# A graph network's edge stage: every third tile gets its per-edge sum by an indirect load and an accumulating indirect load in place of a gather matmul

### Which function is being tuned?

```python
row, col = (edge_index[0], edge_index[1])
m_in = jnp.concatenate([h[row], h[col]], axis=1)
m = jax.nn.relu(m_in @ msg_W1 + msg_b1) @ msg_W2 + msg_b2
ew = jax.nn.sigmoid(jax.nn.relu(edge_attr @ edge_W1 + edge_b1) @ edge_W2 + edge_b2)
m = m * ew
agg = jax.ops.segment_sum(m, col, num_segments=n)
```

### What was edited?

Tiles 2, 5, 8 and so on to 65 are `FAR`, 22 in all; the other 44 are `NEAR`. A far tile has no gather matmuls, no `add_sources` and no one-hot matrix for the gather: POOL loads its rows of `hA` by an indirect load into one of three buffers `pre`, waits for it, and issues a second indirect load from `hB`, which adds in flight, into the same buffer; ACT reads the sum there. For that, ACT copies `hB` in full into `hB_rows` and stores it in DRAM ahead of the stage, and waits for the store before its first message, whose `m32` buffer lies on the same bytes. Near tiles work as before. The weight sums get matmuls of their own, of two columns, two for each tile, straight from `ewp`, and POOL's per-tile copies go, those of the indices (`src_col`) too; two small operations are added when the sums are read out. The loads of destination indices move to SP. All loops of the stage are unrolled, and each near `gather` is issued ahead of the scatter of the tile two before it.

```diff
+FAR = [n for n in range(TILES) if n % 3 == 2]
+NEAR = [n for n in range(TILES) if n % 3 != 2]
+FAR_BEFORE = [sum(f < n for f in FAR) for n in range(TILES)]
...
-        ewp = r(6144, 2, TILES)
-        msg = r(8448, 2, 2, D + 2)
+        ewp = r(6144, TILES, 2)
+        msg = r(8448, 2, 2, D)
...
+        pre = [tmp[:, 0], tmp[:, 1], g(3840, D)]
+        hB_rows = g(0, NT, D)
...
-            weights(unit("gat1.0"), len(UNITS))
+            weights(unit("gat1.0"), unit("agg1"))
+            def load_indices(n):
+                if n >= 2:
+                    sp.wait_ge(ohg_here, GROUP * (n - 1))
+                dst = d["edges"][1:2, n * GROUP * P:(n + 1) * GROUP * P]
+                sp.dma_start(ixe[:, n % 2], dst.to_broadcast([P, GROUP * P])).then_inc(ixe_here[n % 2], 16)
+            for n in range(2):
+                load_indices(n)
+            weights(unit("agg1"), unit("agg2"))
+            for n in range(2, 2 * STEPS):
+                load_indices(n)
+            weights(unit("agg2"), len(UNITS))
...
-            def load_indices(i, s):
-                reached(pool, ohg_here, i, 6, GROUP * (s - 1))
-                dst = d["edges"][1:2, bass.ds((i * 2 + s) * GROUP * P, GROUP * P)]
-                pool.dma_start(ixe[:, s], dst.to_broadcast([P, GROUP * P])).then_inc(ixe_here[s], 16)
-            def set_sources(i, q):
-                k = q % AHEAD
-                reached(pool, gsum_here, i, 6, q + 1 - AHEAD)
-                pool.tensor_copy(src_col[:, k:k + 1], idx[:, 0, bass.ds(i * 6 + q, 1)]).then_inc(src_set, 1)
-                pool.wait_ge(src_set, i * 6 + (q + 1))
-            def gather_sources(q):
-                k = q % AHEAD
-                pool.indirect_dma_start(hA[:, k], None, d["hA"], bass.IndirectOffsetOnAxis(ap=src_col[:, k:k + 1], axis=0)).then_inc(hA_here[k], 16)
-            def pool_tiles(i, last):
-                for q in range(6):
-                    if q + 2 < 6:
-                        set_sources(i, q + 2)
-                    elif not last:
-                        set_sources(i + 1, q - 4)
-                    reached(pool, scat_done, i, 6, q - 1)
-                    pool.tensor_copy(msg[:, q % 2, :, D:D + 1], ewp[:, :, bass.ds(i * 6 + q, 1)]).then_inc(sew_here, 1)
-                    if q + 2 < 6 or not last:
-                        gather_sources(q + 2)
-                    if q in (1, 4) and not last:
-                        load_indices(i + 1, q // GROUP)
-            for s in range(2):
-                load_indices(0, s)
+            def gather_near(m):
+                if m >= AHEAD:
+                    pool.wait_ge(gsum_here, m - AHEAD + 1)
+                of = bass.IndirectOffsetOnAxis(ap=idx[:, 0, NEAR[m]:NEAR[m] + 1], axis=0)
+                pool.indirect_dma_start(hA[:, m % AHEAD], None, d["hA"], of).then_inc(hA_here[m % AHEAD], 16)
+            def gather_far(p):
+                if p >= AHEAD:
+                    pool.wait_ge(m32_here, 2 * (FAR[p - AHEAD] + 1))
+                of = bass.IndirectOffsetOnAxis(ap=idx[:, 0, FAR[p]:FAR[p] + 1], axis=0)
+                pool.indirect_dma_start(pre[p % AHEAD], None, d["hA"], of).then_inc(pre_here[p % AHEAD], 16)
+            def add_far(p):
+                pool.wait_ge(pre_here[p % AHEAD], 32 * (p // AHEAD) + 16)
+                of = bass.IndirectOffsetOnAxis(ap=idx[:, 1, FAR[p]:FAR[p] + 1], axis=0)
+                pool.indirect_dma_start(pre[p % AHEAD], None, d["hB"], of, compute_op=ALU.add).then_inc(pre_here[p % AHEAD], 16)
             pool.wait_ge(hA_stored, 16)
-            for q in range(2):
-                set_sources(0, q)
-                gather_sources(q)
-            pool.wait_ge(ew_split, 1)
-            pool_tiles(0, False)
-            with pool.Fori(1, STEPS - 1) as i:
-                pool_tiles(i, False)
-            pool_tiles(STEPS - 1, True)
+            for m in range(AHEAD):
+                gather_near(m)
+            for p in range(2):
+                gather_far(p)
+            pool.wait_ge(hB_stored, 16)
+            add_far(0)
+            for p in range(len(FAR)):
+                if p + 1 < len(FAR):
+                    add_far(p + 1)
+                for m in (2 * p + 3, 2 * p + 4):
+                    if m < len(NEAR):
+                        gather_near(m)
+                if p + 2 < len(FAR):
+                    gather_far(p + 2)
...
             for t in range(NT):
-                ins = act.activation(two(hB[:, t, 0]), rows(job("msgB"), t), ACT.Copy)
-                if t == 0:
-                    step(ins)
-            ins.then_inc(act_took, 1)
+                act.activation(two(hB[:, t, 0]), rows(job("msgB"), t), ACT.Copy).then_inc(hB_hi, 1)
+            for t in range(NT):
+                act.activation(two(hB_rows[:, t]), rows(job("msgB"), t), ACT.Copy).then_inc(hB_copied, 1)
+            act.wait_ge(hB_hi, NT)
+            act.wait_ge(hB_copied, NT)
+            act.sem_inc(act_took, 1)
+            act.dma_start(by_tile(d["hB"]), hB_rows).then_inc(hB_stored, 16)
             split_to(unit("msg2"), 2)
-            def messages(i):
-                for q in range(2 * GROUP):
-                    m = q % 2
-                    act.wait_ge(gsum_here, i * 6 + (q + 1))
-                    reached(act, msg_here, i, 6, q - 1)
-                    reached(act, scat_done, i, 6, q - 1)
-                    w = ew[:, bass.ds(i * 6 + q, 1)]
-                    act.activation(msg[:, m, 0, 0:D], gsum[:, m], ACT.Relu, scale=w).then_inc(m32_here, 1)
-                    act.activation(m32[:, m], gsum[:, m], ACT.Relu, scale=w).then_inc(m32_here, 1)
-            messages(0)
-            with act.Fori(1, STEPS) as i:
-                messages(i)
+            def message(n):
+                m, p = n % 2, FAR_BEFORE[n]
+                if n in FAR:
+                    act.wait_ge(pre_here[p % AHEAD], 32 * (p // AHEAD) + 32)
+                    before = pre[p % AHEAD]
+                else:
+                    act.wait_ge(gsum_here, NEAR.index(n) + 1)
+                    before = gsum[:, NEAR.index(n) % 2]
+                if n >= 2:
+                    act.wait_ge(msg_here, n - 1)
+                    act.wait_ge(scat_done, n - 1)
+                act.activation(msg[:, m, 0], before, ACT.Relu, scale=ew[:, n:n + 1]).then_inc(m32_here, 1)
+                act.activation(m32[:, m], before, ACT.Relu, scale=ew[:, n:n + 1]).then_inc(m32_here, 1)
+            act.wait_ge(hB_stored, 16)
+            for n in range(TILES):
+                message(n)
...
-            def onehots(i, q):
-                s = q // GROUP
-                dve.wait_ge(ixe_here[s], i * 16 + 16)
-                reached(dve, scat_done, i, 6, q - 5)
-                for t in range(NT):
-                    dve.tensor_scalar(ohg[:, q, t], ixe[:, s, (q % GROUP) * P:(q % GROUP + 1) * P], node_id[:, t:t + 1], None, ALU.is_equal)
-                dve.tensor_scalar(ohs[:, q], iota[:, 0:N], idf[:, 1, bass.ds(i * 6 + q, 1)], None, ALU.is_equal).then_inc(ohg_here, 1)
-            def add_sources(i, q):
-                m = q % 2
-                dve.wait_ge(gat_done, i * 6 + (q + 1))
-                dve.wait_ge(hA_here[q % AHEAD], i * 32 + 16 * (q // AHEAD + 1))
-                reached(dve, m32_here, i, 12, 2 * (q - 1))
-                dve.tensor_tensor(two(gsum[:, m]), ps[:, other + 2 * m:other + 2 * m + 2, 0:HALF], two(hA[:, q % AHEAD]),
-                                  ALU.add).then_inc(gsum_here, 1)
-            def split_message(i, q):
-                m = q % 2
-                dve.wait_ge(m32_here, i * 12 + 2 * (q + 1))
-                dve.tensor_tensor(msg[:, m, 1, 0:D], m32[:, m], msg[:, m, 0, 0:D], ALU.subtract).then_inc(msg_here, 1)
+            def onehots(n):
+                g, q, s = n // GROUP, n % (2 * GROUP), n // GROUP % 2
+                if n >= 5:
+                    dve.wait_ge(scat_done, n - 5)
+                if n not in FAR:
+                    dve.wait_ge(ixe_here[s], 16 * (g // 2 + 1))
+                    for t in range(NT):
+                        dve.tensor_scalar(ohg[:, q, t], ixe[:, s, (q % GROUP) * P:(q % GROUP + 1) * P], node_id[:, t:t + 1], None, ALU.is_equal)
+                dve.tensor_scalar(ohs[:, q], iota[:, 0:N], idf[:, 1, n:n + 1], None, ALU.is_equal).then_inc(ohg_here, 1)
+            def add_sources(m):
+                dve.wait_ge(gat_done, m + 1)
+                dve.wait_ge(hA_here[m % AHEAD], 16 * (m // AHEAD + 1))
+                if m >= 2:
+                    dve.wait_ge(m32_here, 2 * (NEAR[m - 2] + 1))
+                at = other + 2 * (m % 2)
+                dve.tensor_tensor(two(gsum[:, m % 2]), ps[:, at:at + 2, 0:HALF], two(hA[:, m % AHEAD]), ALU.add).then_inc(gsum_here, 1)
+            def split_message(n):
+                m = n % 2
+                dve.wait_ge(m32_here, 2 * (n + 1))
+                dve.tensor_tensor(msg[:, m, 1], m32[:, m], msg[:, m, 0], ALU.subtract).then_inc(msg_here, 1)
...
-            def edge_tiles(i, last):
```

(114 more changed lines are left out.)

### What did one profiled run look like?

One profiled execution on the slowest core, in us unless ns is written; L12 is line 12 of the kernel. 1 busy time (PEld: TensorE's weight loads), 2 busy tenths in 40 slices (PEclk: granted clock), 3 DMA queues, 4 the chain that ended last, 5 costly groups with the idle time before them and its releaser, 6 DMA issues.

```text
span 1331.9 us, 18527 instructions
## 1 busy us (share of the span) xinstructions
PE 1217.2 (91%) x6234; PEld 1062.8 (80%) x6234; DVE 873.6 (66%) x1320; ACT 613.0 (46%) x705; POOL 415.8 (31%) x396
## 2 busy tenths in 40 slices
PE   6789998999999989999988997999899899999896
PEld 3468977667699777676877987997899899999885
DVE  7995625999754269997734535432775688888555
ACT  2244324777633257775332334322333465565431
POOL 3420001889700029895000000000000367777200
PEclk9999998999999989999998978989999899999998
DMA  6327527333055273330421510330455755555240
GB/s 197 116 87 260 165 73 235 96 95 95 0 168 188 78 207 95 95 95 29 153 75 41 166 48 1 110 116 1 133 189 159 246 155 150 160 152 156 65 143 24
DMA packets 51917, 160.36 MB, mean 120 GB/s; under 512 B 6114, under 2 KB 8880, under 8 KB 51728
## 3 DMA queue, kind: packets, MB, share of 16 engines
q1 hardware_dynamic: 41392, 116.57, 29.4%
q0 software_dynamic: 7968, 36.97, 9.3%
q10 hardware_dynamic: 2496, 5.97, 1.2%
HBM read 150.05 MB, written 7.86 MB: 119 GB/s over the span
## 4 chain that ended last, share of the span: by engine, by line
PE 75%; DVE 9%; ACT 4%; DMA 4%; issue 3%; POOL 2%; SPq 1%; ACTq 0%; POOLq 0%; DVEq 0%
PE ps L1396 32%; PE ps L1557 11%; PE ps L1545 6%; PE ps L1701 6%; PE ps L1689 5%; PE ps L1655 4%; PE ps L1456 3%; PE ps L1609 2%; PE ps L1529 2%; DMA G<-hA_rows,src_col 2%; DMA G<-in_L_gnn_query_embs 1%; PE ps L1446 1%; PE ps L1596 1%; DVE G L1094 1%; PE ps L1631 1%
## 5 line engine op out<-in xcount | busy, mean ns | idle before, releaser
L942 DVE TENSOR_TENSOR wlo<-raw,whi 128x1536 fp32r<-128x1536 f32 x108 | 189.4, 1758 | 168.4 <-ACT whi L672 167.7
L672 ACT ACTIVATE whi<-raw 128x1536 fp32r<-128x1536 f32 x108 | 160.4, 1487 | 215.3 <-PE ps L1396 199.6
L1094 DVE TENSOR_TENSOR G<-ps,G 128x768 f32<-128x768 f32 x256 | 241.5, 957 | 22.9 <-ACT ps L788 10.8
L585 POOL TENSOR_TENSOR raw<-G 128x768 f32<-128x768 f32 x128 | 233.2, 1823 | 61.4 <-DVE G L1094 32.5
L788 ACT ACTIVATE ps<-ps 128x768 f32<-128x768 f32 x256 | 203.2, 795 | 61.6 <-PE ps L1545 61.3
L1545 PE MATMUL ps<-R 128*128 128x384 f32 x512 | 205.0, 484 | 12.0 <-DVE G L1094 6.5
L1557 PE MATMUL ps<-raw,cst 128*128 128x384 f32 x512 | 208.0, 490 | 2.7 <-ACT raw L782 1.4
L1396 PE MATMUL ps<-whi,thi 128*128 128x384 f32 x672 | 173.9, 340 | 17.0 <-DVE tlo L956 9.4
L1396 PE MATMUL ps<-whi,tlo 128*128 128x384 f32 x672 | 172.6, 338 | 0.0
L1396 PE MATMUL ps<-wlo,thi 128*128 128x384 f32 x672 | 172.5, 337 | 0.0
L1545 PEld LDWEIGHTS ps<-R 128*128 128x128 f32 x512 | 98.5, 196 | 82.9 <-issue 12.5
(11 more groups left out here) (166 smaller groups left out, 1524.6 us busy)
## 6 DMA issues: line engine op xcount, KB each, us to landing
raw<-in_weights SPq DMA_DIRECT2D x108, 768.0 KB, 4.4
G<-in_L_gnn_query_embs SPq DMA_DIRECT2D x64, 192.0 KB, 4.9
R<-qg_parts SPq DMA_DIRECT2D x32, 192.0 KB, 3.7
R<-hg_parts SPq DMA_DIRECT2D x24, 192.0 KB, 3.0
G<-in_edges POOLq DMA_DIRECT2D x22, 192.0 KB, 3.6
G<-in_edge_attr_T SPq DMA_DIRECT2D x22, 147.0 KB
G<-in_query_T SPq DMA_DIRECT2D x2, 768.0 KB, 5.1
qg_parts<-R ACTq DMA_DIRECT2D x2, 768.0 KB, 7.0
```

The costliest lines, as they stand in the source:

```text
L585: pool.tensor_tensor(psumm[:, s], prod[:, k % 4, 0], prod[:, k % 4, 1], ALU.add).then_inc(sum_done[s], 1)
L672: act.activation(whi[:, p % PIECES], raw[:, p % PIECES], ACT.Copy).then_inc(w_hi, 1)
L942: dve.tensor_tensor(wlo[:, p % PIECES], raw[:, p % PIECES], whi[:, p % PIECES], ALU.subtract).then_inc(w_lo, 1)
L1094: dve.tensor_tensor(two(prod[:, k % 4, a]), slot(k, a), two(qrep[:, s, a]), ALU.mult).then_inc(mul_done[turn_of(k, a)[0]], 1)
```

### How fast was the old version?

| | before |
|---|---|
| median of 3 runs | 1329.95 us (1327.63 to 1332.42) |
| the profiled execution, its own time | 1333.62 us |
| span of the profiled execution | 1331.9 us |
| mean granted TensorE clock | 0.962 |
| PE busy | 1217.2 us, 91% |
| DVE busy | 873.6 us, 66% |
| ACT busy | 613.0 us, 46% |
| POOL busy | 415.8 us, 31% |
| first to last scatter matmul begun | 1060.0 to 1252.5 us |

### What happened to the run time?

Run time went up by 2.3%.

The changed kernel took 1360.22 us (median of 4; 1355.29 to 1361.41), 1.0233 times the kernel before (95% interval 1.0205 to 1.0261): 31 us slower, where 11 us faster were forecast. The profiled execution has a span of 1358.8 us against 1331.9 us.

What follows compares the result with a forecast made beforehand. PE was taken to bound the edge stage. Saving 0.55 us in each of 22 triples (12 us) and losing 2 us at the start gave 1330 - 12 + 2 = 1320 us; predicted 1319 us, range 1303 to 1338.

Steps and rivals of the forecast that it cites:

- PE as the limit of the stage before: Edge stage before the change: PE limits, gathers and scatters end to end, eight matmuls in about 1.41 us.
- PE's need of 7.6 us for a triple: Edge stage: 8.5 us of PE slots, less 1.41 for eight matmuls, plus 0.5 for six two-column ones at half a slot.
- GpSimd's loop, taken at 7.3 us: POOL's loads in the edge stage: far load lands in 4.0 us, then three issues at 1.1 us each, per triple.
- The way to a slower kernel that the prediction named: Edge stage: slow accumulating load or landing over 6 us makes POOL's loop 9.3 us a triple, 1343 us; slower: chance 0.17.
- A DMA share near 0.8: DMA engines in the edge stage: busy half the time before, nearing 0.8 with four indirect loads for three in less time.
- The pace of 8.2 us a triple: Edge stage: 8.2 us expected instead of PE's 7.6 as other limits are close; 0.55 us saved in each of 22 triples.
- The 2 us at the start: Ahead of the edge stage: ACT's two extra copies and the store it waits for cost about 2 us while PE idles.

### Why was the prediction wrong?

Three loads have names here. A near gather brings rows of `hA` for a near tile, a far gather brings those of a far tile, and the accumulating load adds rows of `hB` to the latter. A triple is two near tiles and one far.

**The cause.** The changed kernel is slower because GpSimd, which issues all indirect loads in program order, waits in each turn for the far gather that it issued last in the turn before, and the near gathers of the next tiles stand behind that wait. A turn takes 10.3 us for three tiles, where the kernel before took 8.8. With the same loads and the near gathers moved ahead of the wait the kernel took 1318.7 us, and with the far gather issued a turn earlier 1322.1 us; as changed it took 1360.2 us.

**PE as the limit of the stage before: right.** PE ran its matmuls nearly end to end. Its weight loads for the scatters sat idle 14.3 us of the stage's 193, mostly for DVE's split. With all tiles on PE and two more slots in each, the unrolled kernel had PE busy in 50.00 of 50.00 us and took 1332.4 us.

**PE's need of 7.6 us for a triple: right as a sum, with two errors that cancelled.** The two-column matmuls were taken at half a slot and cost a whole one, 0.167 us; the other slots were taken at 0.177 us and need 0.167. 46 slots make 7.7 us.

**GpSimd's loop, taken at 7.3 us: this is the step that failed, by the size of its terms.** The wait for one's own load had been seen, and its loop was listed among the limits that lie close behind PE. It was summed as 4.0 us from issue to landing and three issues of 1.1 us. Measured: the far gather's issue 1.0 and 4.5 us more until it landed, 5.5 in all; the accumulating load's issue 1.67; two near gathers 2.2; and 0.3 us ahead of each of three issues, 0.9. That is 10.3 us, and the starts of the accumulating loads, 1058.4 to 1264.4 us in 20 turns, give the same 10.3. Three things were missed: an accumulating load takes longer to issue than a plain one (1.04 us in the same place when it did not add), there is a gap ahead of each issue, and a landing time read where loads were issued 2.9 us apart does not hold for the last of four issued back to back. Issued a turn earlier, as the first of its burst, the far gather landed in a median of 4.0 us, as before; as the last of it, 5.5. With a plain second load it still took 5.3, and with no far tiles, loads 3 us apart and the index loads on SyncE, a gather took 4.3, so most of the delay comes from its place in the burst.

The Trainium skill, "DMA: Bandwidth & Descriptors", section "Anatomy of one DMA — SWDGE (gpsimd) path", fits a DMA that GpSimd issues at 2.0 us plus its bytes at 436 GB/s, which for 393 KB makes, as an estimate, 2.9 us. If GpSimd's 1.1 us for the issue come ahead of that, the 4.0 us from issue to landing agree with it for loads 2.9 us apart; the 5.5 us of a load behind three others do not. Its section "Rules for kernel authors" says that an accumulating DMA reads its destination first and writes it later, so that one must wait for the semaphore of any earlier DMA on those bytes. By that rule the wait can't be dropped; no run here tried it without, and both fast orders keep it; they only put work, or a whole turn, in front of it.

**The range of outcomes.** The way to a slower kernel that the prediction named, a loop of 9.3 us and 1343 us, was the right mechanism and again too small. It asked for a landing of over 6 us with issues at 3.3; measured were a landing of 5.5 (1.5 more than the 4.0 forecast) and issues with their gaps at 4.8 (1.5 more again). Its chance, 0.17 for any slower outcome, rested on a loop believed to have 0.9 us to spare.

**A DMA share near 0.8: right where the loop did not wait, 0.82 to 0.86 with the far gather a turn earlier, and 0.63 to 0.64 in the changed kernel.** There the queue ran empty in each turn, and next to nothing moved for some 3 us, so bandwidth was not the limit.

**The pace of 8.2 us a triple: the number is right once the loop is out of the way, the reason partly luck.** With the far gather a turn earlier a triple takes 8.24 us. It was taken as PE's 7.6 and something for limits close behind, without a row for the difference. The difference is a wait of PE for DVE's split, 0.50 us in each triple, which the prediction did not name.

**The 2 us at the start: too small.** From ScalarE's first copy of `hB` to the first scatter it is 11.0 us before and 14.6 us after, 3.6 us more; with the far gather a turn earlier it is 15.9, with the near gathers ahead of the wait 14.1. The store of `hB` takes 8.6 us to land, and ScalarE waits 6.7 us of it. In those orders the scatters span 9.0 and 10.1 us less than before, where 12 were forecast. Less the longer start, that leaves a gain of 7 to 9 us by the medians, where 10 were added up; and it belongs to kernels with another order than the one that was forecast.

**Not in the prediction: the clock.** PE's longest idle stretches had half-speed stretches behind them (6.0 us idle until 1174.1 us, 4.9 until 1099.0 and 4.4 until 1130.7), with a granted clock of 0.88 to 0.93 from 1060 to 1250 us, where the kernel before and both fast orders have 1.00 from 1100 to 1200 us. GpSimd's turn of 10.3 us has no term of PE in it, so the waiting accounts for the turn by itself; what the clock adds besides was not measured apart.

### What carries over to other kernels?

When an engine that issues loads in order gets a load that depends on another load, add up its whole loop, issue by issue, and ask what stands behind the dependent wait: put the independent loads ahead of it, or give the first load a whole turn of lead. Read a landing time where loads follow one another as they will in the new kernel. In a profile, an issuing engine that never waits for a free buffer but waits for its own data in each turn is the one that sets the pace, however idle it looks (POOL was busy for less than half of the stage).

### What did the runs show of the hardware?

- An indirect load of 128 rows of 3 KB took 1.67 us to issue from GpSimd when it accumulated and 1.04 us in the same place when it did not. Issue times are not fixed: with the near gathers ahead of the wait, where each waited for DVE, a near gather took 1.42 us and an accumulating load 1.58.
- With its weights loaded anew, a matmul of two columns took PE the same 0.167 us as one of 384 (300 matmuls in 50.00 us of busy PE).
- The same plain indirect load landed 4.0 us after its issue as the first of a burst of four and 5.5 us as the last; the near gathers behind an accumulating load in the first of these orders took 6.0 us. All are medians.
